# A Trainium2 block kernel: one merged mixer stage with mirrored half tables, and part of the operand splitting on GpSimd

## The edit

- The two mixer stages become one function with one block, so that nothing separates prologue and groups; the buffers of the groups lie in the space of raw x, once it is used.
- The parameters are turned onto 128 partitions first. The exponentials and angles then stay on VectorE; the complex arithmetic of the modes goes to GpSimd as 51 ordered steps. Layer-norm statistics follow the angles on VectorE instead of standing between the steps.
- Phases are made for 64 positions, half a step from the centre of the chunk; ScalarE writes both halves of a table from them, one mirrored. The magnitudes come from 7 doubling products per group on GpSimd. The carry factors `step` are worked out once, in the prologue.
- W and the bias are centred by products on TensorE, and copied by ScalarE.
- Raw x is normalised in rows 0, 1, 2, 4, 6 on ScalarE, 3 and 5 on GpSimd, 7 on VectorE, and GpSimd normalises chunk 7 of all rows.
- `lower_x` moves from VectorE to GpSimd.

The diff, cut to its core:

```diff
-C_ID, C_POW, C_MASK = 0, P, P + T
-C_END = C_MASK + J
-def mixer_prologue(nc, io, sh):
+C_ID, C_POW, C_MASK = 0, P, P + HT
+C_CEN = C_MASK + J
+C_END = C_CEN + KD * D
+def mixer(nc, io, sh):
+    TERMS = ((0, 0), (0, 1), (1, 0))
+    HQ = GQ // 2
+    ROUNDS = GQ // 2
+    ACT_ROWS, POOL_ROWS, DVE_ROWS = (0, 1, 2, 4, 6), (3, 5), (7,)
...
+            def do(ins):
+
+                steps[0] += 1
+                ins.then_inc(late, 1)
+                pool.wait_ge(late, steps[0])
+
+            def complex_product(out_re, out_im, a, b):
+
+                do(tt(prod[:], pairs[:, a].unsqueeze(2).broadcast_to([P, 2, 2, Q]),
+                      pairs[:, b].unsqueeze(1).broadcast_to([P, 2, 2, Q]), ALU.mult))
+                do(tt(out_re, prod[:, 0, 0], prod[:, 1, 1], ALU.subtract))
+                do(tt(out_im, prod[:, 0, 1], prod[:, 1, 0], ALU.add))
+
...
+            def reciprocal_root(r):
+
+                pair = slice(2 * r, 2 * r + 2)
+                pool.wait_ge(var_ready, r + 1)
+                ts(nmr[:, pair], small[:, 0, pair], -0.5, None, ALU.mult).then_inc(rstd_ready, 1)
+                tt(rstd[:, pair], small[:, 3, pair], minus_half[:], ALU.pow).then_inc(rstd_ready, 1)
+                pool.wait_ge(rstd_ready, 2 * r + 2)
+                tt(nmr[:, pair], nmr[:, pair], rstd[:, pair], ALU.mult).then_inc(nmr_ready, 1)
+
+            def normalise(tiles):
+                for b, c in tiles:
+                    pool.wait_ge(nmr_ready, b // 2 + 1)
+                    last = ts(xn[:, :, c * B + b], xraw[:, b, c], rstd[:, b, c:c + 1], nmr[:, b, c:c + 1],
+                              ALU.mult, ALU.add)
+                last.then_inc(norm_pool, 1)
+
+            def magnitudes(g):
+
+                if g >= 2:
+                    pool.wait_ge(tab_done, 2 * g - 2)
+                for k in range(7):
+                    n = 2 ** k
+                    if k > 0:
+                        pool.wait_ge(mag_step, MAG_STEPS * g + k)
+                    tt(mag[:, g % 2, :, P - 2 * n:P - n], mag[:, g % 2, :, P - n:P],
+                       powers[:, k, group(g)].unsqueeze(2).broadcast_to([P, GQ, n]), ALU.mult).then_inc(mag_step, 1)
...
+            def lower_x(g):
+                pool.wait_ge(x_hi, g + 1)
+                tt(xg[:, g % 2, 1], xn[:, g * GC:(g + 1) * GC], xg[:, g % 2, 0], ALU.subtract).then_inc(x_lo, 1)
...
+            do(ts(w[:, 16], freq[:], P / 2 - 0.5, None, ALU.mult))
+            do(ts(w[:, 17], w[:, 16], MAGIC, None, ALU.add))
+            do(ts(w[:, 17], w[:, 17], MAGIC, None, ALU.subtract))
+            tt(w[:, 8], w[:, 17], w[:, 16], ALU.subtract).then_inc(centre_angle, 1)
+            pool.wait_ge(par_step, EARLY)
+            do(tt(t0, ea, ea, ALU.mult))
...
+            reciprocal_root(0)
+            pool.wait_ge(inverse_done, 1)
+            do(ts(inv, inv, 2.0 * K_SCALE, None, ALU.mult))
+            do(ts(pairs[:, A_, 0], ea, -1.0, None, ALU.mult))
+            do(ts(pairs[:, A_, 1], pairs[:, A_, 1], -1.0, None, ALU.mult))
+            complex_product(pairs[:, P_, 0], pairs[:, P_, 1], N_, A_)
...
+            magnitudes(0)
+            reciprocal_root(1)
+            complex_product(pairs[:, N_, 0], pairs[:, N_, 1], Y_, E_)
+            complex_product(dd[:, 0, :, 0], dd[:, 0, :, 1], N_, W_)
+            do(ts(dd[:, 1, :, 0], dd[:, 0, :, 1], 1.0, None, ALU.mult))
+            do(ts(dd[:, 1, :, 1], dd[:, 0, :, 0], -1.0, None, ALU.mult))
+            complex_product(pairs[:, P_, 0], pairs[:, P_, 1], E_, E_)
+            complex_product(pairs[:, Y_, 0], pairs[:, Y_, 1], P_, X_)
+            do(tt(step[:, 0, :, 0], pairs[:, Y_, 0], powers[:, 7], ALU.mult))
+            do(tt(step[:, 1, :, 0], pairs[:, Y_, 1], powers[:, 7], ALU.mult))
+            do(ts(step[:, 1, :, 1], step[:, 0, :, 0], 1.0, None, ALU.mult))
+            do(ts(step[:, 0, :, 1], step[:, 1, :, 0], -1.0, None, ALU.mult))
+            assert steps[0] == LATE, steps[0]
+            kernel_weights(0)
+            normalise(tiles_of((3,), SOON))
+            reciprocal_root(2)
+            normalise(tiles_of((5,), SOON))
+            reciprocal_root(3)
+            for b in range(B):
+                normalise([(b, C - 1)])
+            kernel_weights(1)
+            magnitudes(1)
+            lower_x(0)
+            for g in range(2, G):
+                magnitudes(g)
+                lower_x(g - 1)
+                kernel_weights(g)
+            lower_x(G - 1)
...
+                act.activation(trig[:, 1, :, HT:P], im[:], ACT.Sin, scale=-TWO_PI).then_inc(trig_step, 1)
+                act.activation(trig[:, 1, :, 0:HT], im[:, :, ::-1], ACT.Sin, scale=TWO_PI).then_inc(trig_step, 1)
...
+            act.activation(e1, alpha[:], ACT.Exp)
+            act.activation(th, alpha[:], ACT.Tanh, scale=0.5).then_inc(decay_ready, 1)
+            for k in range(8):
+                last = act.activation(powers[:, k], alpha[:], ACT.Exp, scale=float(2 ** k))
+            last.then_inc(powers_ready, 1)
...
+            trigonometry(0)
+            normalise(0)
+            normalise(1)
+            act.wait_ge(small_in, 16)
+            act.activation(b_cols[:], b_raw[:].unsqueeze(2).broadcast_to([P, KD, P]), ACT.Copy).then_inc(spread_b, 1)
+            normalise(2)
+            normalise(4)
+            act.wait_ge(w_turned, 1)
+            act.activation(sh["wp"][:, 0], ps_w, ACT.Copy, scale=W_SCALE).then_inc(w_hi, 1)
+            act.activation(sh["bias"][:], ps_bias, ACT.Copy)
+            act.activation(sh["b1"][:], ps_b1, ACT.Copy).then_inc(out_of_w, 1)
+            normalise(6)
...
             def states(g, i):
 
                 pe.wait_ge(tin_ready, ROUNDS * g + i + 1)
+                if g == 0 and i == 0:
+                    pe.wait_ge(norm_act, len(ACT_ROWS))
+                    pe.wait_ge(norm_pool, len(POOL_ROWS))
+                    pe.wait_ge(norm_dve, len(DVE_ROWS))
...
 
+            pe.wait_ge(const_in, 32)
+            pe.wait_ge(par_in, 80)
+            for k, src in enumerate((logs[:, 0:P], None, par[:, 0], par[:, 1], par[:, 2])):
+                if src is None:
+                    pe.wait_ge(dt_spread, 1)
+                    src = par[:, 3]
+                last = pe.transpose(ps_par[:, k], src, ident[0:Q, 0:Q])
+            last.then_inc(par_turned, 1)
...
             def tables(g):
+
                 if g >= 2:
                     dve.wait_ge(y_ready, J * (g - 1))
-                for k, part in enumerate((re, im)):
-                    dve.wait_ge(trig_step, 3 * g + 2 + k)
-                    tt(tab[:, g % 2, k], part[:], mag[:, group(g)], ALU.mult).then_inc(tab_done, 1)
-
-            def carries(g):
-
-                if g >= 2:
-                    dve.wait_ge(rec_step, REC_STEPS * (g - 1))
-                dve.wait_ge(tab_done, 2 * g + 2)
-                ends = [tab[:, g % 2, k, :, P:T] for k in range(2)]
-                to = step[:, g % 2]
+                dve.wait_ge(mag_step, MAG_STEPS * g + MAG_STEPS)
                 for k in range(2):
-                    ts(to[:, k, :, k:k + 1], ends[0], 1.0, None, ALU.mult).then_inc(step_done, 1)
-                    ts(to[:, k, :, 1 - k:2 - k], ends[1], (1.0, -1.0)[k], None, ALU.mult).then_inc(step_done, 1)
+                    dve.wait_ge(trig_step, TRIG_STEPS * g + (5, 3)[k])
+                    tt(tab[:, g % 2, k], trig[:, k], mag[:, g % 2], ALU.mult).then_inc(tab_done, 1)
 
...
-            def lower_x(g):
-                dve.wait_ge(x_hi, g + 1)
-                tt(xg[:, g % 2, 1], xn[:, g * GC:(g + 1) * GC], xg[:, g % 2, 0], ALU.subtract).then_inc(x_lo, 1)
-
...
+            phases(0)
+            statistics(0)
+            dve.wait_ge(late, 6)
+            dve.reciprocal(w[:, 5], w[:, 9]).then_inc(inverse_done, 1)
+            statistics(1)
+            variance(0)
+            for r in range(1, B // 2):
+                statistics(2 * r)
+                statistics(2 * r + 1)
+                variance(r)
+            tables(0)
+            for b in DVE_ROWS:
+                normalise(b)
+            phases(1)
+            dve.wait_ge(w_hi, 1)
+            stt(out=sh["wp"][:, 1], in0=ps_w, scalar=W_SCALE, in1=sh["wp"][:, 0], op0=ALU.mult,
+                op1=ALU.subtract).then_inc(out_of_w, 1)
+            lower_k(0)
+            scaled(0)
+            tables(1)
```

More of the change, by code:

```diff
@@ L20 @@
 Q = D // J
-T = P + 1
+HT = P // 2
 GQ = 8
@@ L344, in sem @@
             return ctx.enter_context(nc.semaphore(name))
-        turns = sb("turns", [P, GQ, T])
-        im = sb("im", [P, GQ, T])
-        re = sb("re", [P, GQ, T])
-        tab = sb("tab", [P, 2, 2, GQ, T])
-        step = sb("step", [P, 2, 2, GQ, 2])
+        logs = sb("logs", [Q, P + J])
+        par = sb("par", [Q, 4, P])
+        raw = sb("raw", [P, 2, Q])
+        ex = sb("ex", [P, 5, 2, Q])
+        w = sb("w", [P, 19, Q])
+        pairs = sb("pairs", [P, 8, 2, Q])
+        prod = sb("prod", [P, 2, 2, Q])
+        powers = sb("powers", [P, 8, Q])
+        alpha = sb("alpha", [P, Q])
```

(220 more changed lines are left out.)

352 lines of the change are left out of this document (81 added, 271 removed).

## The computation

```
dt = exp(log_dt); A = -exp(log_A_real) + 1j * A_imag; dtA = A * dt
C = (C_real + 1j * C_imag) * (exp(dtA) - 1) / A
K = 2 * einsum('dn,dnl->dl', C, exp(dtA * t)).real        # 32 modes n, t = 0..1023
y = causal_convolution(layernorm(x), K)                   # by FFT in the reference
x = x + layernorm(gelu(y) @ W.T + b)
h = layernorm(x)                                          # 8 experts of 256 tokens per batch pair
x = x + layernorm(gelu(h @ w1[e] + b1[e]) @ w2[e] + b2[e])
```

## The kernel as it stood

| what | us |
|---|---|
| measured time, median of 3 runs | 686.04 |
| the profiled execution's own time | 688.74 |
| its span | 686.9 |
| VectorE busy, first 20 us / 20 to 40 / 40 to 60 / 60 to 72 us | 10.64 / 19.90 / 19.73 / 11.04 |
| GpSimd busy, 20 to 40 / 40 to 60 us | 17.56 / 18.30 |
| VectorE busy, 100 to 120 us | 19.14 |
| TensorE busy, 100 to 120 us, and its granted clock | 16.00, 0.76 |
| GpSimd busy, 100 to 120 us | 1.23 |
| TensorE busy, 330 to 500 us (feed-forward) | 169.45 |

### One profiled run, no edit

The page is one execution under the profiler, slowest core; times in us unless marked ns, Lnnn a source line. Parts: engine busy times, 40 slices in busy tenths (PEclk is TensorE's granted clock), DMA queues, the critical chain, the costliest instruction groups (busy, mean ns, idle before and its releaser), DMA issues. The chain is left out here.

```text
span 686.9 us, 15279 instructions
## 1 busy us (share of the span) xinstructions
PE 539.2 (78%) x6155; PEld 405.4 (59%) x6155; DVE 540.6 (79%) x1273; ACT 407.1 (59%) x625; POOL 134.8 (20%) x155
## 2 busy tenths in 40 slices
PE   0010247877888466899999999999999999999993
PEld 0000236666776443467777777777777777776673
DVE  4999679999998266677888888887888888888553
ACT  1464346676664224667667667667667767766652
POOL 0785200000000013013023023113113112122000
PEclk9999977777778767899999999999999999999998
DMA  7900045443444372220420421421411411200001
GB/s 240 290 8 0 1 125 126 126 116 86 128 103 119 81 229 74 81 93 1 128 95 32 143 81 33 152 71 33 152 72 40 145 70 62 93 9 32 31 31 61
DMA packets 71654, 61.70 MB, mean 90 GB/s; under 512 B 1632, under 2 KB 69536, under 8 KB 71584
## 3 DMA queue, kind: packets, MB, share of 16 engines
q1 hardware_dynamic: 71584, 60.73, 29.0%
HBM read 52.07 MB, written 8.65 MB: 88 GB/s over the span
## 5 line engine op out<-in xcount | busy, mean ns | idle before, releaser
L956 PE MATMUL ps_a<-hT,w 128*128 128x512 f16 x768 | 189.2, 383 | 4.0 <-ACT a L854 2.5
L973 PE MATMUL ps_f<-w,a 128*128 128x256 f16 x1536 | 187.3, 273 | 0.0
L973 PEld LDWEIGHTS ps_f<-w,a 128*128 128x128 f16 x1536 | 151.3, 98 | 28.2
L851 ACT ACTIVATE a<-ps_a,b_now 128x512 f16<-128x512 f32 x128 | 88.2, 689 | 121.6 <-PE ps_a L956 121.5
L1090 DVE TENSOR_TENSOR a<-a 128x512 f16<-128x512 f32 x128 | 87.1, 689 | 77.1 <-ACT a L854 74.5
L800 POOL TENSOR_TENSOR rstd_c<-var,minus_half_c 128x4 f32<-128x4 f32 x48 | 63.9, 1331 | 352.2 <-DVE var L1029 352.2
L956 PEld LDWEIGHTS ps_a<-hT,w 128*128 128x128 f16 x768 | 75.6, 99 | 71.0 <-issue 3.5
L854 ACT ACTIVATE a<-ps_a,b_now 128x512 f32<-128x512 f32 x128 | 87.5, 684 | 0.7 <-DVE a L1090 0.7
L477 PE MATMUL psT<-constants,tab 128*128 128x128 f32 x128 | 33.6, 414 | 66.9 <-DVE tab L572 61.3
L477 PEld LDWEIGHTS psT<-constants,tab 128*128 128x128 f32 x128 | 21.7, 208 | 73.6 <-DVE tab L572 62.5
L935 PE MATMUL ps_z<-wp,yT 128*128 128x256 f16 x384 | 52.0, 290 | 8.9 <-DVE yT L1033 4.8
(11 more groups left out here) (153 smaller groups left out, 824.5 us busy)
## 6 DMA issues: line engine op xcount, KB each, us to landing
toep<-kpad SPq DMA_DIRECT2D x8, 2048.0 KB, 9.6
w_raw<-in_L_ffn_w_dram SPq DMA_DIRECT2D x16, 1024.0 KB, 5.3
xraw<-in_L_attn_x_dram SPq DMA_DIRECT2D x8, 1024.0 KB, 11.4
xin<-in_L_attn_x_dram SPq DMA_DIRECT2D x16, 512.0 KB, 5.4
out_dram<-ff SPq DMA_DIRECT2D x16, 512.0 KB, 3.0
b<-in_L_ffn_b_dram SPq DMA_DIRECT2D x8, 128.0 KB, 4.6
kpad<-ksb SPq DMA_DIRECT2D x32, 4.0 KB
wp_raw<-in_L_attn_W_dram SPq DMA_DIRECT2D x1, 256.0 KB, 5.4
```

The costliest lines, as they stand in the source:

```text
L851: act.activation(a16[:, k % 2, 0, f], ps_a[:, f % A_BANKS], ACT.Gelu_apprx_tanh, scale=1.0 / W_SCALE, bias=b)
L956: last = pe.matmul(ps_a[:, f % A_BANKS], w1[:, k // 2, wk, h, f * P:(f + 1) * P], hT[:, k % 2, xk, h].rearrange("p t n -> p (t n)"), start ...
L973: last = pe.matmul(ps_f[:, r, t], a16[:, k % 2, ak, f, tokens], w2[:, k // 2, wk, f], start=(t == 0 and f == 0 and n == 0), stop=(t == 1 a ...
```

## A guess before measuring

It took GpSimd's chain to bound the prologue, a second loop almost as long as VectorE's work the groups, and TensorE the unchanged feed-forward. Gains of 3 + 3.5 + 1 = 7.5 us gave 678.5 us, 8 chances in 10 for 671 to 687.

## On the chip

New time over old: 0.9977, so close to no change.

The changed kernel takes 684.81 us (median of 20 runs, 682.44 to 686.56); the kernel before, run 20 times beside it, takes 686.18 us. The ratio is 0.9977, with a 95% interval of 0.9967 to 0.9987: faster by 1.4 us, where 7.5 us were forecast. The profiled execution of the changed kernel took 683.93 us, with a span of 682.1 us.

A forecast was written before the change was run, and what follows sets the result against it.

The forecast's parts named there:

- The new prologue puts the first states at 78 to 80 us: Prologue: with GpSimd's chain as the limit, TensorE's first states start near 78 to 80 us, 3 to 5 us earlier.
- The rival that GpSimd's small steps would be much slower: Prologue: small steps slow while VectorE streams; last reciprocal root 86 us, first states near 91, about 690 us; slower overall: 0.16.
- GpSimd's steady work, about 9 us a group, fits beside the 18 us period: Mixer groups: GpSimd's regular work of about 9 us per group fits within the 18 us period.
- 0.3 to 0.7 us gained per group, as a second loop is almost as long: Mixer groups: VectorE loses some 4.5 of 18.3 us, but another loop limits the gain to 0.3 to 0.7 us each.
- The second loop: Mixer groups: after `between`, two table products, about 2.4 us of TensorE's 3.16 us idle, stay; only 0.7 was VectorE's delay.
- About 1 us more at the first table: Mixer's first table: about 1 us gained beyond the per-group gains, some 3 us together with them.
- The last group gains about 1 us from an earlier recurrence: Last mixer group: an earlier recurrence gains about 1 us.
- the sum: Whole kernel: 3 us for groups and first table, 3.5 for the prologue, 1 for the last group: 7.5 us.

The follow-up runs named there:

- run 20: Not a label of one run: the kernel before, unchanged, was run 20 times beside the changed kernel; it takes 686.18 us.

## Looking back

### Why the prediction was right on the prologue and wrong on the groups

**The main cause.** The change won 5.5 us in the prologue and lost 3.7 of them in the groups, where 3 more, and 1 in the last group, were forecast, because VectorE's sums of two SBUF operands stand still while GpSimd's 4.2 us subtraction of the lower half of x runs. VectorE was relieved of 18.3 us over the mixer and stood still 24.4 us more in its sums. With that one step back on VectorE and all else of the change kept, the kernel took 678.51 us, 6.3 us less than the changed one and 7.5 us less than before. The kernel before with that step alone moved to GpSimd took 696.04 us, 10 us more. With the subtraction on GpSimd, but cut into eight instructions, no sum took over 0.87 us, where the longest took 4.16 us. The Trainium skill, page "SBUF — State Buffer", section "Who interferes with whom", states that a VectorE instruction with two SBUF inputs contends with a GpSimd instruction that reads SBUF, and that the pair of ports which the two engines share is an exclusive lock. The trace agrees with that rule: two sums took 4.42 us against 0.69, and a product with one PSUM operand kept its 1.08 us.

**"The new prologue puts the first states at 78 to 80 us": the path was right, the number half a microsecond too late.** They came at 77.54 us (83.06 before). The prices of GpSimd's chain held: a power with its small steps 3.5 us (once 4.4), 64-column steps 0.3 to 0.4 us, a complex product about 1.5 us, two rows of x 4.8 and 5.0 us; the last reciprocal root came at 71.6 us, where 74 was reckoned, and ScalarE's last row behind it took 4.4 us. The rival that GpSimd's small steps would be much slower did not come about. VectorE mostly ran statistics then, with one tensor operand, at 0.41 us each as in the kernel before; where it ran two table products, at 43.0 us, a GpSimd product of 256 columns took 1.71 us in place of 0.73.

**"GpSimd's steady work, about 9 us a group, fits beside the 18 us period": the step that failed.** The amount was a little low (10.4 to 11.9 us a group: the subtraction 4.2, the weights 1.0 to 3.0, the magnitudes 4.7 to 5.3), and it did fit, as GpSimd still stood idle for 6 to 10 us ahead of each subtraction but the first. What was put at nothing is what this work does to VectorE while it runs: 24.4 us more in the sums, 3.05 us a group. The rival named only the other direction, VectorE slowing GpSimd, and only in the prologue. Rows of the kernel before already showed that the two engines can hold each other up: the power of 16 columns took 4.88 us beside VectorE's table arguments, and 2.90 us elsewhere.

```profile
50.45 4.88 POOL L176 TENSOR_TENSOR rstd<-small,minus_half 128x16 f32<-128x16 f32 x1
54.74 2.29 DVE L93 TENSOR_TENSOR magnitudes<-constants,modes 128x2064 f32<-128x2064 f32 x1
```

The magnitudes, which also moved to GpSimd, seem to have a smaller price: VectorE's recurrence, with the same instructions, took 53.0 us over the mixer for 48.5 before, and 54.7 with the subtraction back on VectorE; in the kernel before with only the subtraction moved it kept its 48.3 us. No run moved the magnitudes back alone, so their share is not shown.

**"0.3 to 0.7 us gained per group, as a second loop is almost as long": the sign was wrong, the loop was right.** The period from one group's turn to the next grew from 18.34 to 18.83 us. Two of the six were 20.1 us: there the subtraction held the first pair of sums (4.4 us), so that all behind it came late, and the table products took 2.97 us for 2.38, beside GpSimd's magnitudes. The other four were 17.9 to 18.6 us, with only the second pair held (3.5 us). With the subtraction back on VectorE the period is 17.89 us, a gain of 0.45 us, within what was forecast. The second loop exists: with most of the subtraction left out on both engines VectorE waited 2.6 us for TensorE and the time stayed at 678.97 us. But the two table buffers are not the only thing that keeps the period so long. With a third one the time was 679.15 us, and VectorE waited 2.3 us for ScalarE's sines instead.

**"About 1 us more at the first table": wrong.** Of the 5.5 us won at the first states, 4.8 were left at the turn of group 1; two sums there took 3.44 us. With the subtraction in eight pieces that turn began 1.84 us earlier, 6.6 us ahead of the kernel before, so the 1 us was there to be had.

**"The last group gains about 1 us from an earlier recurrence": wrong, nothing.** From the turn of group 7 to the end of the last `between` it is 30.11 us before and after. TensorE waited for the Toeplitz rows from memory there, 6.83 us before and 6.79 us after (the row before, then the row after):

```profile
229.45 4.54 PE L522 MATMUL psY<-xg,toep 128*128 128x64 f16 x96 [6.83 <-DMA toep<-kpad]
227.54 4.60 PE L478 MATMUL psY<-big 128*128 128x64 f16 x96 [6.79 <-DMA big<-kpad]
```

**The kernel with the subtraction back on VectorE took the 678.5 us that were forecast: luck in the terms.** Its first states came 5.5 us earlier, where the sum had 3.5; its groups won 1.3 us up to the end of the last `between`, where the sum had 3 and 1 for the last group; and 0.7 us lie behind the mixer.

### What to carry to other kernels

Before work goes from VectorE to GpSimd, look at what VectorE will run beside it: in these traces its sums of two SBUF operands stood still for the rest of GpSimd's instruction, while a product with a PSUM operand (1.08 us) and the layer-norm statistics (0.41 us) kept their times. The price is how long one GpSimd instruction lasts there, not GpSimd's share of the period: 2.28 us were given away here, and 3.05 us per group came back as standing still. When an engine is relieved, list every other loop of the same length first. Here the period was 17.9 us with the subtraction on VectorE; with most of it left out it was 18.0 us, held by the two table buffers, and with a third buffer 17.7 us, held by ScalarE's sines.

### What the runs showed of the hardware that was not expected

- The same subtraction of 128 x 2048 took 4.16 us on GpSimd (median) and 2.28 us on VectorE. The Trainium skill, page "GPSIMD Engine Reference", section "Elementwise — side-by-side cycle accounting", gives 4,497 and 2,293 ns for an f32 addition of that length; the trace agrees for VectorE and is 8% lower for GpSimd, with one f16 operand and an f16 result.
- Cutting GpSimd's instruction in eight raised its own time from 4.2 to 6.6 us in the mean, and the mixer still ended 1.3 us earlier (682.17 us for the whole kernel, 2.6 us less).
- A stalled instruction counts as busy: VectorE showed 19.25 us of 20 from 180 to 200 us in the changed kernel, and of the 35.5 us in its sums over the mixer only some 11 were work (an estimate: the same sums took 11.1 us in the kernel before).
